# A longer TensorE loop, a fixed place for VectorE's loop, and another way to write the last block

**Trace summary.** How to read it: one execution, slowest core, us unless ns; L and a number is a source line. 1 busy time by engine, 2 the same in 40 slices (tenths; PEclk the granted TensorE clock), 3 DMA queues, 4 the chain that set the end, 5 groups by cost and what they waited for, 6 DMA issues and landing times.

```text
span 3933.9 us, 182398 instructions
## 1 busy us (share of the span) xinstructions
PE 3851.7 (98%) x74592; PEld 2739.0 (70%) x74592; DVE 3008.0 (76%) x15209; ACT 1771.4 (45%) x8362; POOL 273.9 (7%) x284
## 2 busy tenths in 40 slices
PE   6999999999999999999999999999999999999998
PEld 4577777777777777777767777777777777777775
DVE  4777777777777777777777777777777777777776
ACT  1344444444444444444444444444444444444443
POOL 0000000000000000000000000000000000000001
PEclk8999999999999999999999999999999999999999
DMA  9411111111111111111111111111111111111111
GB/s 373 146 26 31 30 32 31 30 28 29 30 33 30 30 31 27 29 32 32 27 33 27 27 33 32 27 32 27 28 31 33 29 30 27 30 29 32 32 28 29
DMA packets 139938, 162.35 MB, mean 41 GB/s; under 512 B 24248, under 2 KB 94904, under 8 KB 137968
## 3 DMA queue, kind: packets, MB, share of 16 engines
q1 hardware_dynamic: 138384, 149.57, 14.0%
q10 hardware_dynamic: 704, 1.12, 0.1%
q0 software_dynamic: 32, 0.07, 0.0%
HBM read 65.13 MB, written 17.30 MB: 21 GB/s over the span
## 4 chain that ended last, share of the span: by engine, by line
PE 86%; DVE 5%; ACT 4%; issue 1%; POOL 0%; ACTq 0%; POOLq 0%; DVEq 0%
PE bank L910 47%; PE bank L899 23%; PE bank L840 6%; PE bank L871 6%; DVE zt L1098 2%; ACT bank L998 2%; PE bank L845 1%; PE bank L876 1%; ACT gt L1012 1%; DVE z L1104 1%; DVE arena L1132 1%; DVE parts L1110 1%; ACT os L1017 1%; DVE h_st L1140 1%; PE bank L930 0%
## 5 line engine op out<-in xcount | busy, mean ns | idle before, releaser
L910 PE MATMUL bank<-wh_hi,h_st 128*32 128x256 f16 x32768 | 1866.2, 274 | 21.1 <-DVE h_st L1140 6.8
L910 PE MATMUL bank<-wh_lo,h_st 128*32 128x256 f16 x32768 | 1856.3, 273 | 4.5 <-issue 4.5
L1012 ACT ACTIVATE gt<-z 128x64 f32<-128x64 f32 x2048 | 512.3, 250 | 2023.1 <-DVE z L1104 2023.1
L1098 DVE STREAM_TRANSPOSE zt<-bank 128x256 f32<-128x256 f32 x2048 | 921.3, 450 | 351.7 <-PE bank L910 348.2
L899 PE MATMUL bank<-wx_m,arena 128*128 128x512 f32 x2056 | 1156.0, 644 | 0.5 <-issue 0.5
L910 PEld LDWEIGHTS bank<-wh_hi,h_st 128*32 128x32 f16 x32768 | 870.8, 96 | 306.3 <-DVE h_st L1140 210.2
L998 ACT ACTIVATE bank<-arena,turn_mask 128x256 f32<-128x256 f32 x2050 | 943.1, 460 | 17.0 <-DVE arena L1182 17.0
L910 PEld LDWEIGHTS bank<-wh_lo,h_st 128*32 128x32 f16 x32768 | 879.1, 97 | 13.2
L1110 DVE SCALAR_TENSOR_TENSOR parts<-gt 128x32 f32<-128x32 f32 x2048 | 392.6, 192 | 243.7 <-ACT gt L1012 243.7
L1104 DVE TENSOR_TENSOR z<-zt 128x64 f32<-128x64 f32 x2048 | 458.4, 224 | 35.2
L1125 DVE TENSOR_TENSOR h_st<-os,tc 128x16 f16<-128x16 f32 x2048 | 355.8, 174 | 160.3 <-ACT tc L1023 160.3
(11 more groups left out here) (126 smaller groups left out, 1486.9 us busy)
## 6 DMA issues: line engine op xcount, KB each, us to landing
arena<-arena SPq DMA_DIRECT2D x1040, 64.0 KB, 2.0
arena<-in_L_cond_W_dram SPq DMA_DIRECT2D x16, 2048.0 KB, 13.5
arena<-in_x_dram SPq DMA_DIRECT2D x144, 128.0 KB, 3.2
out_dram<-arena SPq DMA_DIRECT2D x264, 64.0 KB, 1.7
wx_m<-in_L_cond_Wh_dram SPq DMA_DIRECT2D x4, 1024.0 KB, 17.9
arena<-in_L_cond_Wx_dram SPq DMA_DIRECT2D x4, 1024.0 KB, 10.4
arena<-in_L_cond_W_dram SPq DMA_DIRECT2D x1, 1024.0 KB, 6.3
arena<-in_L_cond_base_up_dram SPq DMA_DIRECT2D x1, 1024.0 KB, 8.9
```

The lines of the kernel that those rows point to most:

```text
L910: mm = nc.tensor.matmul(z_bank[n_half][32 * q:32 * q + 4 * NB, 0:256], h_st[:, parity, kb, :], wh_v[part][:, kb, :, q, 64 * n_half:64 * n_ ...
L1012: nc.scalar.activation(gt[half][:, 0:8, :], z[half][:], ACT.Tanh, scale=gate_s).then_inc(gt_ok[half], 1)
L1098: nc.vector.transpose(zt[half][:].rearrange("p a b -> p (a b)"), z_bank[half][:, 0:256]).then_inc(zt_ok[half], 1)
```

**Old kernel.**

| what | value |
| --- | --- |
| time, median of 3 runs | 3938.51 us (3937.73 to 3938.76) |
| time of the profiled execution | 3936.87 us |
| its span in the profile | 3933.9 us |
| PE (TensorE) busy | 3851.7 us, 98% |
| DVE (VectorE) busy | 3008.0 us, 76% |
| ACT (ScalarE) busy | 1771.4 us, 45% |
| POOL (GpSimd) busy | 273.9 us, 7% |
| PE's share of the chain that ended last | 86% |
| granted TensorE clock, mean | 0.994 |

**Reference program.**

```python
x = x + L0(x, cond_1024, ...)     # per token: base_down, gelu, base_up, and low-rank terms of rank 8
x = x + L1(x, cond_1024, Wx, Wh, b)

def L1(x, h0, Wx, Wh, b):
    xz = einsum('ntd,dk->ntk', x, Wx) + b
    def step(carry, xz_t):
        prev_h, prev_c = carry
        ai, af, ao, ag = split(xz_t + prev_h @ Wh, 4, axis=1)
        next_c = sigmoid(af) * prev_c + sigmoid(ai) * tanh(ag)
        next_h = sigmoid(ao) * tanh(next_c)
        return (next_h, next_c), next_h
    return scan(step, (h0, 0), xz over the 1,024 tokens)
```

**Modification.** TensorE's loop has 2 passes of 16 blocks (512 steps) in place of 8 passes of 4, and its head slot goes from 220 to 168. VectorE's loop gets a head slot, 36. The last block no longer goes through GpSimd: VectorE makes four sums and four transposes in buffers of their own, ScalarE scales two halves, and SyncE and ScalarE's queue store one half each.

```diff
--- before.py
+++ after.py
@@ -653,6 +653,8 @@
         xz_ev = [take(P, D) for _ in range(2)]
         y_t = take(P, 2 * P)
         y_n = [take(P, D) for _ in range(TT)]
+        y_last = take(P, KC, 2 * P)
+        y_end = [take(P, D) for _ in range(TT)]
         h_st = sb("h_st", [P, 4, KC, 4 * NB], F16)
         zt = [sb(f"zt{i}", [P, 8, 32], F32) for i in range(2)]
         z = [sb(f"z{i}", [P, 8, NB], F32) for i in range(2)]
@@ -688,6 +690,10 @@
         y_ok = sem("y_ok")
         y_free = pair("y_free")
         st_y = sem("st_y")
+        sum_ok = sem("sum_ok")
+        end_turned = sem("end_turned")
+        end_ok = sem("end_ok")
+        st_end = pair("st_end")
 
         z_bank = banks[0:2]
         proj_bank = banks[2:4]
@@ -704,7 +710,7 @@
             return (wx32[kb][:, g * D:(g + 1) * D].rearrange("p (q r h b) -> p h q b r", q=KC, h=2, b=2)[:, h],
                     wx_m[:, kb].rearrange("p (q h g b r) -> p h g q b r", q=KC, h=2, g=G, b=2)[:, h, g])
 
-        MIX_END, HEAD = 32, 220
+        MIX_END, HEAD, DVE_HEAD, PE_BLOCKS = 32, 168, 36, 16
         HALVES_A_STEP, TERMS = 3, KC + 1
         UM0, MID0 = 0, 2 * KC
         VM0 = MID0 + 2 * KC * TERMS
@@ -723,6 +729,12 @@
         MID_AT = [step_after(MID0, 2 * TERMS * (lc + 1)) for lc in range(KC)]
         OUT_AT = [step_after(OUT0, 2 * TERMS * (B + 1)) for B in range(KC)]
         X2_AT = [s + (s % KC == 1) for s in OUT_AT]
+
+        def store_end(engine, tt):
+
+            for q in range(KC):
+                engine.dma_start(out_v[NBLK - 1, q, :, BPT * tt:BPT * (tt + 1)],
+                                 y_end[tt][32 * q:32 * q + 32].rearrange("p (b j) -> p b j", b=BPT)).then_inc(st_end[tt], 16)
 
         with nc.Block() as block:
             @block.sync
@@ -768,13 +780,14 @@
                             if k == 3:
                                 store_y(n, 0)
                         store_y(n, 1)
-                for tt in range(TT):
-                    store_y(NBLK, tt)
+                sp.wait_ge(end_ok, 1)
+                store_end(sp, 0)
                 for buf in range(2):
                     sp.wait_ge(ld_seed[buf], 16 * KC * (KC * NBLK + 2))
                 sp.wait_ge(ld_x[0], 16 * KC * (NBLK // 2 + 2))
                 sp.wait_ge(ld_x[1], 16 * KC * (NBLK // 2 + 2))
-                sp.wait_ge(st_y, 16 * NB * (NBLK + 1))
+                sp.wait_ge(st_y, 16 * NB * NBLK)
+                sp.wait_ge(st_end[0], 16 * KC)
 
             @block.gpsimd
             def _(pool):
@@ -808,9 +821,6 @@
                             pool.wait_ge(h32_ok[1], n * TB + Y_SCALE_AT[i])
                             pool.sem_inc(pace["pool"], 1)
                             y_scale(n, i)
-                for i in range(KC):
-                    y_sum(NBLK, 0, i, NBLK * TB)
-                    y_scale(NBLK, i)
 
             @block.tensor
             def _(pe):
@@ -961,10 +971,10 @@
                     project(KC, 0, kb, 0, 1)
                 pe.wait_ge(seed_ok[0], 1)
 
-                with nc.Fori(0, NBLK // XS, engines=[mybir.EngineType.PE], hint_back_edge=True,
+                with nc.Fori(0, NBLK // PE_BLOCKS, engines=[mybir.EngineType.PE], hint_back_edge=True,
                              head_slot={mybir.EngineType.PE: HEAD}) as r:
-                    for blk in range(XS):
-                        n = XS * r + blk
+                    for blk in range(PE_BLOCKS):
+                        n = PE_BLOCKS * r + blk
                         for s in range(TB):
                             t = n * TB + s
                             ahead = KC + 1 + s // KC
@@ -1046,6 +1056,12 @@
                             next_seed(1, t, s)
                             out_gate(1, t)
                             cell_tanh(1, t)
+                for tt in range(TT):
+                    act.wait_ge(end_turned, 2 * tt + 2)
+                    nc.scalar.activation(y_end[tt], y_end[tt], ACT.Copy, scale=1.0 / H_SCALE).then_inc(end_ok, 1)
+                act.wait_ge(end_ok, 2)
+                store_end(act, 1)
+                act.wait_ge(st_end[1], 16 * KC)
 
             @block.vector
             def _(dve):
@@ -1187,7 +1203,8 @@
                     dve.sem_inc(h_ok[half], 1)
                 dve.sem_inc(y_ok, 1)
 
-                with nc.Fori(0, NBLK // XS, engines=[mybir.EngineType.DVE], hint_back_edge=True) as r:
+                with nc.Fori(0, NBLK // XS, engines=[mybir.EngineType.DVE], hint_back_edge=True,
+                             head_slot={mybir.EngineType.DVE: DVE_HEAD}) as r:
                     for blk in range(XS):
                         n = XS * r + blk
                         for s in range(TB):
@@ -1215,8 +1232,19 @@
                             h_high(1, (s + 1) % 4, t)
                             h_full(1, pos, t)
                             h_rest(1, pos, (s + 1) % 4, t)
+                for half in range(2):
+                    dve.wait_ge(h32_ok[half], NBLK * TB)
                 for i in range(KC):
-                    turn_y(NBLK, i)
+                    nc.vector.tensor_tensor(
+                        y_last[:, i].rearrange("p (b c t) -> p b c t", b=2, c=KC),
+                        hs[:, TB:2 * TB, :, 2 * i:2 * i + 2].rearrange("p t c b -> p b c t"),
+                        x2s[:, (XS - 1) * KC:XS * KC, :].rearrange("p c (t b) -> p b c t", b=NB)[:, 2 * i:2 * i + 2],
+                        ALU.add).then_inc(sum_ok, 1)
+                for i in range(KC):
+                    dve.wait_ge(sum_ok, i + 1)
+                    nc.vector.transpose(
+                        y_end[i // 2][:, 2 * P * (i % 2):2 * P * (i % 2 + 1)].rearrange("p (b r c) -> p b c r", b=2, c=KC),
+                        y_last[:, i].rearrange("p (b c t) -> p b c t", b=2, c=KC)).then_inc(end_turned, 1)
 
 
 # ---- launch: one core; inputs and outputs as the reference has them ----
```

**After the run.** The kernel needs nearly the same time, 0.49% less.

The changed kernel takes 3918.13 us (median of 5, 3917.28 to 3918.79) against 3937.73 us in the same comparison (5 runs, 3935.77 to 3938.76): 19.6 us less. The ratio is 0.9951, 95% interval 0.9939 to 0.9963. The profiled execution took 3917.28 us, with a span of 3915.4 us.

A forecast was written before the change was run, and what follows sets the result against it. The prediction took TensorE as the bound in the loop, its work left alone by the change; savings of 5 (turns) + 3 (VectorE's fetches) + 7 (tail) = 15 us off 3938.5 gave 3923.5 us, range 3916 to 3931.5.

The forecast's parts named there:

- TensorE's turns: Back edges of TensorE's loop: 0.8 us for each of seven turns; 512 steps leave six fewer, 5 us less.
- VectorE's stalls: Instruction fetches in VectorE's loop, behind TensorE's 24 waits (6.8 us) for h_st: a new head place saves half, 3 us.
- The tail: Last h to last transpose: 12.7 us of VectorE and GpSimd become about 6, same store behind; saves nearly 7 us.
- The way to end slower: TensorE's fourfold body fetched worse, 0.8 us lost in each of 32 blocks: 26 us, giving 3950 us; slower by over 0.2%: 0.03.

**Why the prediction was right.**

The forecast was 3923.5 us, with a range of 3916 to 3931.5, and faster at 0.84. The time came to 3918.13 us, 19.6 us less and not 15. The main cause is that TensorE no longer stands still at two kinds of places in the recurrence, and that the last block goes a shorter way. The span lost 18.5 us: 11.2 in the recurrence, 7.9 in the tail, from 19.2 to 11.3 (the start grew by 0.6). In the trace of the kernel before, 24 steps in which VectorE stalled were 6.7 us longer in all than ordinary ones, and the steps behind the seven turns of TensorE's loop 6.3 us; in the changed kernel none and 0.4 us are left. With the head of VectorE's loop alone moved, to slot 5, the recurrence took 6.3 us more than in the changed kernel; with TensorE's loop alone put back, 6.8 more. These two make 13.1 and not 11.2, so the split is known to some 2 us.

**TensorE's turns: 5 us, measured 5 to 7.** The step was that each of seven turns costs 0.8 us and six go. In the trace of before a turn costs 0.9 us in the mean, and the change took 5.9 us of the 6.3 away. With TensorE's loop put back to 128 steps at slot 220 and the rest of the change kept, the recurrence took 6.8 us more, in an execution whose turns cost 7.4 us in all; what VectorE's 6.3 leave of the 11.2 is 4.9. But what the step took for granted, that a turn costs something wherever it is, is not so. With a loop of 128 steps and its head at slot 20, seven turns left no gap, and the kernel took 3916.5 us. With the same loop at slot 168 it took 3936.03 us. In the five cases the cost goes with how many instructions stand between the head and the next boundary of 256, and between the last boundary and the closing branch (the slots are counted from 0 to 255; the gaps are those of the first turn):

| steps, head slot | branch slot | instructions ahead of the next block | gaps at the first turn | recurrence, us |
| --- | --- | --- | --- | --- |
| 128, 220 (changed kernel otherwise) | 154 | 36 | 1.01 us after 7 matmuls | 3754.7 |
| 128, 168 | 102 | 88 | 1.86 us at the branch, 0.29 after 33 | 3768.3 |
| 128, 20 | 210 | 236 | none | 3747.0 |
| 512, 220 | 206 | 36 | 0.75 us after 7 matmuls, once | 3748.0 |
| 512, 168 (the changed kernel) | 154 | 88 | 0.11 us after 33 matmuls, once | 3747.9 |

From 7 to 33 matmuls are 26, with their weight loads 52 instructions, exactly 220 - 168. And the gap ends about as long after the head's first instructions can start wherever the head is: 2.8 us in the kernel before, 3.15 and 2.9 at slot 220 with 128 and 512 steps, 3.1 and 3.0 at slot 168 (one turn of each trace). So by these traces the block behind the head's comes about 3 us after the turn, and 36 instructions are too little work to cover that, 88 nearly enough, 236 enough. The Trainium skill (Runtime: NRT & Kernel Launch, "Instruction fetch mechanics") says that a taken branch out of the fetched blocks stalls until the target's block is fetched. The runs agree at slot 102 (1.86 us). At slots 154, 206 and 210, with the kernel's prefetch hint in all of them, nothing stood at the branch. That the fetch of the target starts when the branch's own block is entered would fit, since 102 slots are only some 1.5 us of matmuls and 154 over 3.5, but it was argued from these numbers and not tried.

So the changed kernel got its turns down by having fewer of them, at a place where the branch costs nothing, the same slot 154 as in the kernel before. The size of the term was right, and in part by luck: its premise fails for the loop of 128 steps at slots 20 and 168. The longer loop with the old slot is as good (3918.2 us), the new slot with the old loop loses nearly the whole change: there a turn costs 3.0 us in the mean, 2.3 of it gaps and the rest mostly a granted clock of 0.50 (1.2 GHz) for some 3.4 us behind three of the seven turns. The prediction named the slot only as a danger for the long body; it missed that the slot matters most for the short one, where slot 20 frees the turns and slot 168 makes them dearer.

**VectorE's stalls: 3 us, the term that was mis-sized.** The step was that three lines' eight stalls and TensorE's 24 waits are one thing, that a new place moves the stalls, and that half of the loss stays. The first two were right: with VectorE's head at slot 5 in place of 36 all three groups of stalls came back (2.9, 2.3 and 1.4 us), TensorE's 24 waits with them (6.8 us), and the recurrence took 6.3 us more. Only the half was wrong: at slot 36 none is left. In the order of the program six of the eight passages from one block of 256 to the next then fall at operations that wait for TensorE's sums, for the gates or for tc. That the loss hides behind those waits is argued from the order, not shown by a run; and one of the three stalls, at instruction 1,403, stands at half a block and not at such a passage. What the runs show is that the place of the loop brings the stalls and takes them away.

**The tail: 7 us, measured 7.9.** The step was that some 12.7 us of VectorE and GpSimd in turn become about 6. They took 12.9 us, and the new chain 5.1: sums 2.26 us (2.3 in the prediction's sum, though four at its 0.64 us each would be 2.6), transposes 1.91 (2.5 taken; consecutive ones overlap, four of 0.61 us in 2.0), one scaling 0.63 (0.8 taken). Written that way alone, the kernel took 3931.7 us, 7.2 less than before, and its tail was 8.0 us shorter. The store behind it was taken as unchanged and was, 3.7 against 3.8 us. Whether one queue for both halves would do as well was not tried.

**The way to end slower** was a long body that is fetched badly in each of its 32 blocks. It did not come: in two passes of 512 steps the trace has one gap, at the turn.

**What to carry to other kernels.**

The place of a loop among the blocks of 256 instructions can cost time, and in this kernel the profile showed it: waits for "issue" that come exactly once a pass, always at the same line (seven for TensorE's loop, eight for each of three lines of VectorE's). Before making a body longer, look where its head and its closing branch lie; moving the head of the unchanged loop of 128 steps from 220 to 20 took out the same gaps as four times the code. Head and branch move separately when the body's length changes, so a slot that was tuned for one length is not one for another.

Small stalls on an engine that is not the bottleneck are worth counting against the bottleneck's waits: 24 stalls of a quarter of a microsecond each came out at 6 us of the time in the end. And what a gap costs is better read from the length of the step that it falls in than from the gap: a gap of 0.66 us made a step 0.91 us longer, one of 0.11 us 0.4.

**What the runs showed of the hardware that was not expected.**

- The same loop of 128 steps took 3747.0, 3754.7 or 3768.3 us in the recurrence with its head at slot 20, 220 or 168: 21 us by the place of one loop alone, 3.0 us a turn in the mean at worst.
- The gap after a turn stands at a fixed slot and not at the turn: 7 recurrent matmuls into the next step with the head at 220, 33 with it at 168.
- The cost of a turn differs from turn to turn and between executions of the same loop: a step behind a turn was 0.68 to 1.07 us longer in the trace of before, and 0.78 to 1.32 us with only the last block changed.
- TensorE's stillness of some 2 us can cost more than itself: behind three of seven gaps of 1.86 to 2.43 us the granted clock fell to 0.50 (1.2 GHz) for some 3.4 us, and those turns cost 3.6 to 3.9 us against 2.3 to 2.7 for the others.
- VectorE's stalls stand at multiples of 128 instructions from each other (896 and 128), and only two of the three at a multiple of 256.
